# Sixteen-head perceiver in twelve stages: the last two of eight row blocks of every norm go from VectorE to GpSimd

## Chip, cores and metric

The kernel runs on one core of a Trainium2 chip. The metric is the device time of one launch in microseconds (us). Engines are named as in the profile: PE is TensorE, PEld its weight loads, DVE is VectorE, ACT is ScalarE, POOL is GpSimd, SP is SyncE, which only issues DMAs here.

## What is computed

The reference is a stack of four layers. Each has a cross attention, a self attention of a different kind and a feed-forward part of a different kind (top-2 experts with capacity, wave attention with a GELU block, top-4 and top-8 gated experts). Every one of the twelve stages adds its result to x (16 x 64 tokens, 128 features, float32) and begins with a layer norm without gain or shift:

```python
def _layernorm(x, axis=-1, eps=1e-05):
    m = jnp.mean(x, axis=axis, keepdims=True)
    v = jnp.var(x, axis=axis, keepdims=True)
    return (x - m) / jnp.sqrt(v + eps)
...
    x = x + _L0_xattn_ref(_layernorm(x, axis=-1), ctx_1024, L0_xattn_W, L0_xattn_b)
    x = x + _L0_attn_ref(_layernorm(x, axis=-1), ...)
...
    x = x + _L3_ffn_ref(_layernorm(x, axis=-1), ...)
```

Stage 1 (the self attention of layer 0) has a second norm behind its output, and stage 4 (wave attention) has two norms of its own, so there are fifteen norms, numbered 0 to 14.

## The kernel before

All tokens are in SBUF as x[128, 8, 128]: 1024 tokens in eight blocks (t = 0 to 7) of 128 tokens, a token per partition. Each engine has one program, written out stage by stage, and the engines meet at counting semaphores. There is no scheduler: what stands in a program is done in that order, and a wait holds back all that stands behind it on its engine.

A norm is spread over four engines:

- **DVE**, `dve_norm` (lines 253 to 270). For each half of four blocks: four `bn_stats` (L257), four `bn_aggr` (L260) and one add of eps (L262), which counts up `stats_ready`. Then, again for each half, DVE waits for `rstd_ready` and normalises the four blocks with one `tensor_scalar` each (L267: subtract the mean, multiply by rstd, both read per partition). Each block of a published norm counts up `rows_ready`.
- **POOL**, `pool_rstd` (lines 272 to 276). For each half it waits for `stats_ready` and raises four columns of the variance to the power -0.5 (L275), which counts up `rstd_ready`.
- **PE**, `pe_turn` (lines 283 to 297). In eleven of the thirteen turns it first runs idle matmuls (L281), which only keep it working. Then it waits for each block and transposes it into bank 6 or 7 (L293). A small idle matmul stands behind each of the first three transposes. After each half it counts up `turned`.
- **ACT**, `act_turn` (lines 299 to 306). It copies each turned half into xnt (L304, or L306 with a gain and a shift), which counts up `xnt_ready`. The stage's projections (L309, the helper of nearly all matmuls) read xnt.

Two of the fifteen norms are not published: norm 2 (in `dve_la`, L596, xi into xi, eps 1e-12) and norm 5 (in `dve_wave`, L1805, x into xi). There no transpose follows. DVE itself goes on with the whole of xi, in L598 and in the `bn_stats` of norm 6.

POOL's program (lines 2356 to 2382) holds the powers in the order of the norms. Between them stands what else it does: the indirect DMAs of the routed stages (L814, L821), the spread heads of the attention stages (L1155 to L1168, L1287 to L1297, L1461, L1464, L1447, L1668, L1671), and the picks of the last stage (L2150, `pool_f3`), which are copies of 128 x 128 elements.

Of the kernel before, what the change touches and what calls it, by code (L numbers as in the profile page):

```python
# [18 lines left out]
ALU = mybir.AluOpType  # L19
# [8 lines left out]
T = N // 128  # L28
# [134 lines left out]
def perceiver(nc, xin, ctx_cols, ctx_rows, weights, rows, biases, l0f, l1f, l2f, l3f, cf, cb, ci, out):  # L163
    F_AT, F_COLUMNS = places([(k, v.shape[1]) for k, v in const_columns().items()])
    B_AT, B_COLUMNS = places([(k, v.shape[1]) for k, v in const_bf_columns().items()])
    with ExitStack() as ctx:
        def sb(name, shape, dt=F32):
            return ctx.enter_context(nc.sbuf_tensor(name, shape, dt))

        def sem(name):  # L170
            return ctx.enter_context(nc.semaphore(name))


        x = sb("x", [128, T, D])
        marked = sb("marked", [128, T, D + 2])
        xn = marked[:, :, 0:D]
        xi = sb("xi", [128, T, D])
# [11 lines left out]
        moments = sb("moments", [128, T, 2])  # L189
        variance = sb("variance", [128, T])  # L190
        rstd = sb("rstd", [128, T])
# [23 lines left out]
        def cst(name):  # L215
            at0, width = F_AT[name]
            return cfs[:, at0:at0 + width]
# [9 lines left out]
        def bank(i):  # L227
            return ps[:, i, :]
# [15 lines left out]
        stats_ready = sem("stats_ready")  # L244
        rstd_ready = sem("rstd_ready")
        rows_ready = sem("rows_ready")
        turned = sem("turned")
        xnt_ready = sem("xnt_ready")

# [3 lines left out]
        def dve_norm(dve, n, src, dst, eps, publish=True):  # L253

            for h in range(2):
                for t in range(4 * h, 4 * h + 4):
                    dve.bn_stats(stats[:, t, :], src[:, t, :])  # L257
                dve.drain()
                for t in range(4 * h, 4 * h + 4):
                    last = dve.bn_aggr(moments[:, t, :], stats[:, t, :])  # L260
                dve.drain()
                dve.tensor_scalar(variance[:, 4 * h:4 * h + 4], moments[:, 4 * h:4 * h + 4, 1], eps, None,  # L262
                                  ALU.add).then_inc(stats_ready, 1)
            for h in range(2):
                dve.wait_ge(rstd_ready, 2 * n + h + 1)
                for t in range(4 * h, 4 * h + 4):
                    last = dve.tensor_scalar(dst[:, t, :], src[:, t, :], moments[:, t, 0:1], rstd[:, t:t + 1],  # L267
                                             ALU.subtract, ALU.mult)
                    if publish:
                        last.then_inc(rows_ready, 1)  # L270

        def pool_rstd(pool, n):
            for h in range(2):
                pool.wait_ge(stats_ready, 2 * n + h + 1)
                pool.tensor_tensor(rstd[:, 4 * h:4 * h + 4], variance[:, 4 * h:4 * h + 4], minus_half[:, 4 * h:4 * h + 4],  # L275
                                   ALU.pow).then_inc(rstd_ready, 1)

        def pe_idle_work(pe, count, width=512):

            for _ in range(count):  # L280
                pe.matmul(bank(7)[:, 0:width], cstb("identb"), cstb("causal")[:, 0:width], start=True, stop=True)  # L281

        def pe_turn(pe, m, src, norm=None, pauses=None):
            if norm is not None:
                for signal, value, count in [(None, 0, 8)] if pauses is None else pauses:
                    if signal is not None:
                        pe.wait_ge(signal, value)
                    pe_idle_work(pe, count)
                pe.wait_ge(stats_ready, 2 * norm + 1)
                pe_idle_work(pe, 4)  # L290
            for t in range(T):
                pe.wait_ge(rows_ready, T * m + t + 1)
                last = pe.transpose(bank(6 + t // 4)[:, t % 4 * 128:t % 4 * 128 + 128], src[:, t, :], cst("ident"))  # L293
                if t % 4 == 3:
                    last.then_inc(turned, 1)
                elif norm is not None and t < 4:
                    pe_idle_work(pe, 1, 128)
# [190 lines left out]

        def pe_la(pe, stage, m):
            pe_turn(pe, m, xn, 1)  # L490
            pe.wait_ge(w_loaded[stage], 16)
            for h in range(2):
# [50 lines left out]

        def dve_la(dve, norm):
            dve_norm(dve, norm, x, xn, 1e-5)

            dve.wait_ge(la_q, 2)
# [219 lines left out]
        def pool_clear(pool):  # L767
            pool.memset(slots[:, 2:4, :], 0.0).then_inc(zeros_set, 1)
# [40 lines left out]
        def pool_routed(pool, r):  # L809
            if r.n == 0:  # L810
                pool.wait_ge(cleared, 64)
            pool.wait_ge(rt_slots, 2 * r.n + 1)
            for c in range(2 * T):
                pool.indirect_dma_start(r.sent, bass.IndirectOffsetOnAxis(ap=row_to[:, c:c + 1], axis=0),  # L814
                                        marked[:, c % T, :], None).then_inc(rt_sent, 16)
            pool.wait_ge(rt_slots, 2 * r.n + 2)
            for e in range(8):
                s = e % 4
                pool.wait_ge(rt_rows, 8 * r.n + e + 1)
                for i in range(2):  # L820
                    pool.indirect_dma_start(r.made, bass.IndirectOffsetOnAxis(ap=row_made[:, 2 * e + i:2 * e + i + 1], axis=0),  # L821
                                            result(s)[:, 128 * i:128 * i + 128], None).then_inc(rt_made[s], 16)
                if r.pairs and e % 2:
                    c = 16 + e // 2
                    pool.indirect_dma_start(r.made, bass.IndirectOffsetOnAxis(ap=row_made[:, c:c + 1], axis=0),
                                            result(s - 1)[:, 256:384], None).then_inc(rt_made[s], 16)
# [1528 lines left out]
        @block.gpsimd  # L2355
        def _(pool):
            pool.memset(minus_half[:, :], -0.5).then_inc(half_set, 1)
            pool.wait_ge(half_set, 1)
            pool_clear(pool)
            pool_rstd(pool, 0)  # L2360
            pool_rstd(pool, 1)
            pool_rstd(pool, 2)
            pool_rstd(pool, 3)
            pool_routed(pool, r0)
            for st in range(3, STAGES):
                if st == 4:
                    for n in range(5, 8):
                        if n == 7:
                            pool_wave(pool)
                        pool_rstd(pool, n)  # L2370
                    continue
                pool_rstd(pool, 4 if st == 3 else st + 3)
                if st == 3:
                    pool_l1x(pool)
                if st == 5:
                    pool_routed(pool, r1)
                if st in (7, 10):
                    pool_self(pool, st)
                if st == 9:
                    pool_l3x(pool)  # L2380
                if st == 11:
                    pool_f3(pool)
# [148 lines left out]
```

## Time and profile before

| | |
|---|---|
| median of 3 runs | 1037.51 us (1036.02 to 1038.04) |
| profiled execution, its own time | 1038.61 us |
| its span, first to last instruction | 1036.8 us |
| PE busy | 812.9 us (78%) |
| DVE busy | 641.8 us (62%) |
| ACT busy | 324.3 us (31%) |
| POOL busy | 256.0 us (25%) |
| mean granted TensorE clock | 0.893 of full speed |

The span is one profiled execution; 1.8 us of its time lie around the span. An engine's busy time says how much it does, and not whether anything waits for it. That is read from the chain that ended last and from the timeline of one stretch. A line of the timeline gives start, duration, engine, line of the kernel, operation, what it writes and reads, and how many instructions were merged. In brackets stands how long the engine had been idle before, and what ended that.

### The profile page before, as it was taken

The numbers are of one execution on the slowest core, as the hardware profiler recorded it, in microseconds if no ns is written. First come the engines' busy times: TensorE is split into PE (matmuls) and PEld (weight loads), VectorE is DVE, ScalarE is ACT, GpSimd is POOL, SyncE is SP. The second block draws the span as 40 slices with busy tenths as digits, with TensorE's granted clock in tenths as the row PEclk, the third lists the DMA queues.
The fourth block names the chain that finished last, engine by engine and source line by source line (L and its number), as shares of the span: only waits on it lengthen the run. The fifth ranks groups of instructions, "written<-read, shape, count | busy, mean of one in ns | idle before, by whom it ended". The sixth has DMA issues, their size and how long they took to land.

```text
span 1036.8 us, 18082 instructions
## 1 busy us (share of the span) xinstructions
PE 812.9 (78%) x6610; PEld 517.7 (50%) x6610; DVE 641.8 (62%) x1780; ACT 324.3 (31%) x741; POOL 256.0 (25%) x345
## 2 busy tenths in 40 slices
PE   6862786559585610999689889999997998997997
PEld 3431572234163400676446556666664665645664
DVE  4672127977678471232689787777776667975444
ACT  3100334945216100322225212222224972521221
POOL 1015234740170005033036100000004643610000
PEclk9995897988988655799889999999998998988999
DMA  9321430000000301230100111111101000000110
GB/s 367 155 82 34 114 99 1 2 2 0 0 3 0 122 0 42 82 117 24 44 1 3 40 31 38 38 38 38 38 15 32 3 3 2 3 1 24 39 31 28
DMA packets 26681, 44.91 MB, mean 43 GB/s; under 512 B 3632, under 2 KB 21424, under 8 KB 25584
## 3 DMA queue, kind: packets, MB, share of 16 engines
q1 hardware_dynamic: 24432, 39.43, 11.4%
q0 software_dynamic: 2176, 4.49, 1.3%
q8 instruction: 47, 0.77, 0.3%
q14 instruction: 26, 0.21, 0.1%
HBM read 34.41 MB, written 9.51 MB: 42 GB/s over the span
## 4 chain that ended last, share of the span: by engine, by line
PE 53%; DVE 18%; POOL 8%; ACT 6%; issue 6%; DVEq 5%; DMA 2%; SPq 0%; ACTq 0%; POOLq 0%
PE ps L309 49%; ACT e L1376 3%; POOL sent L814 3%; DVE big L1609 2%; POOL work L1168 2%; PE ps L293 2%; DVEq L1606 1%; DVE stats L257 1%; POOL big L1155 1%; DVEq L1616 1%; DVE e L2003 1%; PE ps L281 1%; POOL rstd L275 1%; DVE moments L260 1%; DVE work L1447 1%
## 5 line engine op out<-in xcount | busy, mean ns | idle before, releaser
L309 PE MATMUL ps<-xnt,slots 128*128 128x512 f32 x424 | 201.4, 600 | 0.3 <-DVE k L2231 0.2
L309 PEld LDWEIGHTS ps<-slots,big 128*128 128x128 f32 (+1 forms) x1168 | 150.5, 191 | 58.8 <-issue 39.8
L309 PE MATMUL ps<-slots,big 128*128 128x128 f32 (+1 forms) x1168 | 154.6, 279 | 8.4 <-DVE big L2125 5.2
L275 POOL TENSOR_TENSOR rstd<-variance,minus_half 128x4 f32<-128x4 f32 x30 | 30.7, 1023 | 372.5 <-DVE variance L262 372.5
L281 PE MATMUL ps<-cbs 128*128 128x512 bf16 (+1 forms) x245 | 65.3, 391 | 72.0 <-DMA sent<-marked,row_to 44.1
L309 PEld LDWEIGHTS ps<-xnt,slots 128*128 128x128 f32 x424 | 73.8, 193 | 57.2 <-issue 55.3
L1938 ACT ACTIVATE work<-ps 128x512 f32<-128x512 f32 x72 | 42.9, 597 | 146.5 <-PE ps L309 146.5
L1023 DVE SCALAR_TENSOR_TENSOR x<-ps,gcol,x 128x128 f32<-128x128 f32 x288 | 81.1, 344 | 6.6
L2125 DVE TENSOR_TENSOR big<-work,ps 128x512 f32<-128x512 f32 x72 | 49.5, 688 | 45.5 <-ACT work L1938 45.1
L281 PEld LDWEIGHTS ps<-cbs 128*128 128x128 bf16 x245 | 24.9, 110 | 103.0 <-DMA sent<-marked,row_to 26.3
L309 PE MATMUL ps<-big,work 64*128 64x128 f32 (+2 forms) x320 | 58.7, 463 | 17.5 <-POOL work L1671 4.6
L309 PE MATMUL ps<-work,slots 128*128 128x320 f32 (+1 forms) x192 | 56.5, 440 | 1.8 <-ACT work L885 0.7
L821 POOL DMA_INDIRECT made<-e,row_made x32 | 30.7, 959 | 85.7 <-DVE e L965 57.7
L309 PE MATMUL ps<-xnt,wsb 128*128 128x512 f32 x100 | 47.5, 623 | 2.1 <-ACT xnt L304 1.1
L814 POOL DMA_INDIRECT sent<-marked,row_to x32 | 31.1, 971 | 68.8 <-DVE row_to L933 59.7
L304 ACT COPY xnt<-ps 128x512 f32<-128x512 f32 x22 | 12.6, 587 | 107.0 <-PE ps L293 107.0
L2214 ACT ACTIVATE work<-ps 128x512 f32<-128x512 f32 x34 | 20.3, 597 | 80.6 <-PE ps L309 80.6
L309 PEld LDWEIGHTS ps<-work,slots 128*128 128x128 f32 x192 | 35.9, 198 | 17.7 <-issue 7.2
L309 PE MATMUL ps<-et,work 128*32 128x64 f32 x1536 | 38.0, 231 | 7.0 <-POOL work L1168 5.9
L977 DVE TENSOR_TENSOR big<-work,ps 128x320 f32<-128x320 f32 x32 | 15.6, 488 | 43.0 <-ACT work L894 42.7
L309 PEld LDWEIGHTS ps<-big,work 64*128 64x128 f32 x320 | 26.6, 210 | 29.0 <-issue 13.1
L2315 DVE TENSOR_TENSOR work<-work,ps 128x512 f32<-128x512 f32 x26 | 17.9, 688 | 34.7 <-ACT work L2214 34.7
(336 smaller groups left out, 1448.8 us busy)
## 6 DMA issues: line engine op xcount, KB each, us to landing
slots<-in_l2f SPq DMA_DIRECT2D x36, 192.0 KB, 2.4
slots<-in_l1f SPq DMA_DIRECT2D x8, 768.0 KB, 4.2
slots<-in_l0f SPq DMA_DIRECT2D x8, 514.0 KB, 4.1
slots<-in_l3f SPq DMA_DIRECT2D x17, 192.0 KB, 2.4
made<-slots SPq DMA_DIRECT2D x2, 1024.0 KB, 15.6
et<-made SPq DMA_DIRECT2D x16, 128.0 KB, 2.6
v<-sent SPq DMA_DIRECT2D x6, 260.0 KB, 3.5
sent<-slots SPq DMA_DIRECT2D x1, 1300.0 KB, 15.3
```

Of the source, the lines that this page charges most:

```text
L275: pool.tensor_tensor(rstd[:, 4 * h:4 * h + 4], variance[:, 4 * h:4 * h + 4], minus_half[:, 4 * h:4 * h + 4], ALU.pow).then_inc(rstd_ready, 1)
L281: pe.matmul(bank(7)[:, 0:width], cstb("identb"), cstb("causal")[:, 0:width], start=True, stop=True)
L293: last = pe.transpose(bank(6 + t // 4)[:, t % 4 * 128:t % 4 * 128 + 128], src[:, t, :], cst("ident"))
L309: return pe.matmul(o, lhs, rhs, start=start, stop=stop)
L814: pool.indirect_dma_start(r.sent, bass.IndirectOffsetOnAxis(ap=row_to[:, c:c + 1], axis=0), marked[:, c % T, :], None).then_inc(rt_sent, 16)
L821: pool.indirect_dma_start(r.made, bass.IndirectOffsetOnAxis(ap=row_made[:, 2 * e + i:2 * e + i + 1], axis=0), result(s)[:, 128 * i:128 * i ...
L1023: return dve.scalar_tensor_tensor(x[:, t, :], src, gate, x[:, t, :], ALU.mult, ALU.add)
L1168: pool.tensor_tensor(l1_values[:, s, :].rearrange("p (j h d) -> p j h d", j=4, d=HD), v[:, b, :].rearrange("p (h d) -> p h d", d=HD).unsqu ...
L1376: last = act.activation(exps[:, s, S * i:S * i + S], bank(2 * s + i // 4)[:, i % 4 * S:i % 4 * S + S], ACT.Exp, bias=low[:, s, i:i + 1], s ...
L1609: dve.tensor_tensor(less[:, s, 0:512].rearrange("p (r i c) -> p r i c", r=2, c=L), sc, top.unsqueeze(3).to_broadcast([128, 2, 4, L]), ALU. ...
L1938: act.activation(silus[:, s % 2, :], bank(2 * (s % 2)), ACT.Silu).then_inc(f.silu, 1)
L2125: dve.tensor_tensor(h_at(s % 2, 0), silus[:, s % 2, :], bank(2 * (s % 2) + 1), ALU.mult).then_inc(f2.h, 1)
```

## The change

In `dve_norm` the second half is two blocks long instead of four: DVE normalises blocks 0 to 5. POOL normalises blocks 6 and 7 with the same operation, directly behind its second power and a wait for that power's own count. It counts them on a new semaphore, `last_rows`. PE waits for `rows_ready` at blocks 0 to 5 (six per published norm now) and for `last_rows` at blocks 6 and 7; the table `NORM_OF_TURN` leaves out the two norms that are not published. DVE ends every norm with a wait for `last_rows`. The callers of `pool_rstd` name source and target where these are not x and xn.

```diff
+        last_rows = sem("last_rows")
+        NORM_OF_TURN = [0, 1, 3, 4, 6, 7, 8, 9, 10, 11, 12, 13, 14]
...
             for h in range(2):
                 dve.wait_ge(rstd_ready, 2 * n + h + 1)
-                for t in range(4 * h, 4 * h + 4):
+                for t in range(4 * h, 4 * h + 4 - 2 * h):
                     last = dve.tensor_scalar(dst[:, t, :], src[:, t, :], moments[:, t, 0:1], rstd[:, t:t + 1],
                                              ALU.subtract, ALU.mult)
                     if publish:
                         last.then_inc(rows_ready, 1)
-
-        def pool_rstd(pool, n):
+            dve.wait_ge(last_rows, 2 * n + 2)
+
+        def pool_rstd(pool, n, src=None, dst=None):
+            src, dst = x if src is None else src, xn if dst is None else dst
             for h in range(2):
                 pool.wait_ge(stats_ready, 2 * n + h + 1)
                 pool.tensor_tensor(rstd[:, 4 * h:4 * h + 4], variance[:, 4 * h:4 * h + 4], minus_half[:, 4 * h:4 * h + 4],
                                    ALU.pow).then_inc(rstd_ready, 1)
+            pool.wait_ge(rstd_ready, 2 * n + 2)
+            for t in (6, 7):
+                pool.tensor_scalar(dst[:, t, :], src[:, t, :], moments[:, t, 0:1], rstd[:, t:t + 1],
+                                   ALU.subtract, ALU.mult).then_inc(last_rows, 1)
...
             for t in range(T):
-                pe.wait_ge(rows_ready, T * m + t + 1)
+                if t < 6:
+                    pe.wait_ge(rows_ready, 6 * m + t + 1)
+                else:
+                    pe.wait_ge(last_rows, 2 * NORM_OF_TURN[m] + t - 5)
...
-            pool_rstd(pool, 2)
+            pool_rstd(pool, 2, xi, xi)
...
-                        pool_rstd(pool, n)
+                        pool_rstd(pool, n, x if n == 5 else xi, xi if n == 5 else xn)
```

The program of POOL from its start to the first indirect DMA (xn is a part of `marked`). Before:

```order
L2357 MEMSET minus_half 128x8
L768 MEMSET slots 128x3072 [waits half_set]
L275 ISA
L275 TENSOR_TENSOR rstd<-variance,minus_half 128x4 [waits stats_ready] x8
L814 DMA sent<-marked,row_to 4096x130 [waits rt_slots,cleared]
```

And now:

```order
L279 TENSOR_TENSOR rstd<-variance,minus_half 128x4 [waits stats_ready] x2
L283 TENSOR_SCALAR marked<-x,moments,rstd 128x128 [waits rstd_ready]
L283 TENSOR_SCALAR marked<-x,moments,rstd 128x128
L279 TENSOR_TENSOR rstd<-variance,minus_half 128x4 [waits stats_ready] x2
L283 TENSOR_SCALAR xi<-xi,moments,rstd 128x128 [waits rstd_ready]
L283 TENSOR_SCALAR xi<-xi,moments,rstd 128x128
L279 TENSOR_TENSOR rstd<-variance,minus_half 128x4 [waits stats_ready] x2
L283 TENSOR_SCALAR marked<-x,moments,rstd 128x128 [waits rstd_ready]
L283 TENSOR_SCALAR marked<-x,moments,rstd 128x128
L825 DMA sent<-marked,row_to 4096x130 [waits rt_slots,cleared]
```

Behind each pair of powers two blocks of 128 x 128 are put in, the first behind a wait for the power just ahead of it.

DVE at norm 2, whose blocks nobody transposes. Before:

```order
L262 TENSOR_SCALAR variance<-moments 128x4
L267 TENSOR_SCALAR xi<-xi,moments,rstd 128x128 [waits rstd_ready]
L267 TENSOR_SCALAR xi<-xi,moments,rstd 128x128 x3
L267 TENSOR_SCALAR xi<-xi,moments,rstd 128x128 [waits rstd_ready]
L267 TENSOR_SCALAR xi<-xi,moments,rstd 128x128 x3
L598 TENSOR_TENSOR xi<-xi,rsb 128x1024
L600 TENSOR_TENSOR x<-x,xi 128x1024
```

And now:

```order
L264 TENSOR_SCALAR variance<-moments 128x4
L269 TENSOR_SCALAR xi<-xi,moments,rstd 128x128 [waits rstd_ready]
L269 TENSOR_SCALAR xi<-xi,moments,rstd 128x128 x3
L269 TENSOR_SCALAR xi<-xi,moments,rstd 128x128 [waits rstd_ready]
L269 TENSOR_SCALAR xi<-xi,moments,rstd 128x128
L609 TENSOR_TENSOR xi<-xi,rsb 128x1024 [waits last_rows]
L611 TENSOR_TENSOR x<-x,xi 128x1024
```

Two blocks are gone from DVE, and its next instruction, which reads all of xi, waits for POOL's count.

PE at the turn of norm 1. Before:

```order
L293 MATMUL ps<-cfs,marked 128x128 [waits rows_ready]
L281 MATMUL ps<-cbs 128x128
L293 MATMUL ps<-cfs,marked 128x128 [waits rows_ready]
L281 MATMUL ps<-cbs 128x128
L293 MATMUL ps<-cfs,marked 128x128 [waits rows_ready] x5
L309 MATMUL ps<-xnt,wsb 128x512 [waits xnt_ready,w_loaded1]
L309 MATMUL ps<-xnt,wsb 128x512 [waits xnt_ready]
```

And now:

```order
L304 MATMUL ps<-cfs,marked 128x128 [waits rows_ready]
L289 MATMUL ps<-cbs 128x128
L304 MATMUL ps<-cfs,marked 128x128 [waits rows_ready] x3
L304 MATMUL ps<-cfs,marked 128x128 [waits last_rows] x2
L320 MATMUL ps<-xnt,wsb 128x512 [waits xnt_ready,w_loaded1]
L320 MATMUL ps<-xnt,wsb 128x512 [waits xnt_ready]
```

The number and the order of PE's instructions are the same; the last two transposes wait for another semaphore. In PE's order all eight transposes stand ahead of the first projection.

## Rows read from the trace of the kernel before

**Rows 1.** The page: span, and each engine's busy time and instructions.

```profile
span 1036.8 us, 18082 instructions
PE 812.9 (78%) x6610; PEld 517.7 (50%) x6610; DVE 641.8 (62%) x1780; ACT 324.3 (31%) x741; POOL 256.0 (25%) x345
```

**Rows 2.** The page: the chain that ended last, by engine and by line.

```profile
PE 53%; DVE 18%; POOL 8%; ACT 6%; issue 6%; DVEq 5%; DMA 2%; SPq 0%; ACTq 0%; POOLq 0%
PE ps L309 49%; ACT e L1376 3%; POOL sent L814 3%; DVE big L1609 2%; POOL work L1168 2%; PE ps L293 2%; DVEq L1606 1%; DVE stats L257 1%; POOL big L1155 1%; DVEq L1616 1%; DVE e L2003 1%; PE ps L281 1%; POOL rstd L275 1%; DVE moments L260 1%; DVE work L1447 1%
```

**Rows 3.** Line L293: what ended PE's idle time before transposes (us, times).

```profile
  DVE marked L267: 19.7, 28
```

**Rows 4.** Timeline at norm 10, all engines (start us, us, engine, line, operation).

```profile
522.29 0.17 DVE L262 TENSOR_SCALAR variance<-moments 128x4 f32<-128x4 f32 x1
522.37 2.36 DVE L267 TENSOR_SCALAR marked<-x,moments,rstd 128x128 f32<-128x128 f32 x8
522.54 1.03 POOL L275 TENSOR_TENSOR rstd<-variance,minus_half 128x4 f32<-128x4 f32 x1 [0.47 <-DVE variance L262]
523.90 0.59 ACT L304 COPY xnt<-ps 128x512 f32<-128x512 f32 x1 [7.18 <-PE ps L293]
524.39 0.34 DVE L267 TENSOR_SCALAR marked<-x,moments,rstd 128x128 f32<-128x128 f32 x1
524.95 2.32 PE L309 MATMUL ps<-xnt,wsb 128*128 128x512 f32 x5
```

**Rows 5.** The chain that ended last, at norm 10 (start us, us, what).

```profile
523.61 0.36 DVE marked L267
524.01 1.10 PE ps L293 x4
```

**Rows 6.** POOL: the power by form (busy, mean ns), then its timeline from 532 us.

```profile
L275 POOL TENSOR_TENSOR rstd<-variance,minus_half 128x4 f32<-128x4 f32 x30 | 30.7, 1023 | 372.5 <-DVE variance L262 372.5
...
532.02 0.40 POOL L1464 TENSOR_TENSOR work<-q,cfs 128x128 f32<-128x128 f32 x1
532.38 0.62 POOL L1461 TENSOR_TENSOR big<-k,cfs 128x256 f32<-128x256 f32 x1
```

**Rows 7.** Timeline at norm 14, DVE and POOL, and the chain where the gates are ready.

```profile
913.81 2.35 DVE L267 TENSOR_SCALAR marked<-x,moments,rstd 128x128 f32<-128x128 f32 x8
914.97 1.09 POOL L2150 CAST pair_pick<-cfs 128x128 bf16<-128x128 f32 x4
915.75 0.31 POOL L2150 CAST pair_pick<-cfs 128x128 bf16<-128x128 f32 x1
...
942.77 1.02 ACT gate_cols L2209
```

**Rows 8.** Timeline at norm 2, DVE: the end of its blocks and what follows.

```profile
61.98 2.35 DVE L267 TENSOR_SCALAR xi<-xi,moments,rstd 128x128 f32<-128x128 f32 x8
64.41 1.23 DVE L598 TENSOR_TENSOR xi<-xi,rsb 128x1024 f32<-128x1024 f32 x1
```

**Rows 9.** Timeline at norm 0, then the chain at norms 9 and 12.

```profile
13.74 1.04 PE L293 MATMUL ps<-cfs,marked 128*128 128x128 f32 x8
...
503.69 3.41 PE ps L281 x8
...
508.67 0.14 issue
...
782.46 4.43 PE ps L309 x34
```

**Rows 10.** Timeline at the longest instruction of L1461, DVE and POOL.

```profile
537.86 1.22 DVE L1596 TENSOR_TENSOR x<-x,rsb 128x1024 f32<-128x1024 f32 x1
538.02 1.53 POOL L1461 TENSOR_TENSOR big<-k,cfs 128x256 f32<-128x256 f32 x1 [4.66 <-DVE v L1595]
```

**Rows 11.** Lines L561 and L548: the same DVE operation from SBUF and from PSUM.

```profile
L561 DVE TENSOR_SCALAR et<-big x1: 694/694/694, 40.3 to 40.3; 128x1024 f32<-128x1024 f32 x1
L548 DVE TENSOR_SCALAR e<-ps,bsb x1: 1283/1283/1283, 34.4 to 34.4; 128x1024 f32<-128x1024 f32 x1
```

## The prediction

> **What bounds the kernel now.** First the page. PE is busy for 78% of the span, DVE for 62%, POOL for 25% [rows 1]: POOL has room, but a share of busy time does not say who is waited for. So next the chain that ended last: 53% of it lies on PE and 18% on DVE, and the lines of a norm (L257, L260, L275, L293) have 1 or 2% each [rows 2]. A norm is short, but it stands alone at the head of each stage: nothing else can run on PE until x is whole and normalised. What PE loses there is seen at its transposes: it sat idle for 19.7 us, 28 times, until a block of DVE was ready [rows 3].
>
> Then one norm in detail. I take norm 10; the others show the same durations within 0.02 us. DVE's second variance ends at 522.46, POOL's second power runs from 522.54 to 523.57, and DVE's eight blocks run from 522.37 to 524.73 [rows 4]. The chain goes through the second power, then a DVE block at 523.61 (block 4, 0.03 us behind the power's end), then the transposes [rows 5]. From 523.61 to 524.39, where the last block starts, are three steps of 0.26 us, though each block is shown with 0.34 us: neighbours overlap. PE has to wait at each of these steps, and starts the first projection (L309) at 524.95, that is 0.22 us behind the end of block 7 [rows 4]. So in a plain norm **the end of block 7 sets the time at which the stage begins**: 1.16 us behind the end of the second power.
>
> **The change, part by part.**
>
> *DVE* loses two blocks in each of fifteen norms, 2 x 0.26 us, and gets a wait for POOL in their place. Blocks 4 and 5 keep their place, so block 5 ends at 523.61 + 0.26 + 0.34 = 524.21. Behind the new wait stand DVE's biases and first evictions of the stage. In the published norms these need PE's output or are not on the chain; only norms 2 and 5 put DVE itself behind it, with L598 starting 0.08 us after the last block's end (61.98 + 2.35 = 64.33) [rows 8] and likewise the `bn_stats` of norm 6.
>
> *POOL* gets two `tensor_scalar` of 128 x 128, with a subtraction, a multiplication and two operands per partition. It waits first for the count of its own power. I give this wait the same 0.08 us as lie between DVE's variance and the power [rows 4], so block 6 starts at 523.65. **The price of this operation on POOL is the unknown on which everything rests**; the trace has no such row. The nearest rows:
> - a copy of 128 x 128: four in 1.09 us with the last shown as 0.31, so a step of (1.09 - 0.31) / 3 = 0.26 us [rows 7]. Block 7 would end at 523.65 + 0.26 + 0.31 = 524.22, 0.51 us earlier than now. This is the low end.
> - a multiplication of two tensors of 128 x 128: 0.40 us, the next instruction starting 0.36 us behind it [rows 6]. Block 7 would end at 524.41, 0.32 us earlier.
> - the power: 1.02 us for only four columns [rows 6], which shows that on POOL arithmetic can cost much more than the data. Two of these give 525.69, 0.96 us later than now. This is the high end.
>
> I take a step of 0.40 and a duration of 0.44 us: near the multiplication, whose two wide inputs weigh about what one wide and two narrow ones do, and a little more for the second operation. Block 7 then ends at 523.65 + 0.84 = 524.49, **0.24 us earlier** than 524.73.
> The Trainium skill, GPSIMD Engine Reference, section 7, gives some 102 cycles to each read command that does not overlap the one before; with two narrow reads at 1.2 GHz added to the copy's step that would be an estimate of 0.26 + 0.17 = 0.43 us, a gain of 0.18 us in a norm and 2.2 us in all. No row here shows it.
>
> There is a cap on the gain. PE's first projection needs ACT's copy of the first half, which ends at 523.90 + 0.59 = 524.49 [rows 4], and at norm 9 the chain shows 0.14 us between such a copy and the projection [rows 9]. So it can't start before 524.63: at most 0.32 us are to be had where a projection follows, however fast POOL is.
>
> *PE* keeps its instructions; only two waits are changed. With block 7 at 524.49 its last transpose and the projection move up by 0.24 us.
>
> *Which norms.* Norm 0: block 7 is ready at 10.4 us, but PE transposes at 13.74 [rows 9], behind keys that wait for a DMA. This also hides anything that a first use of the operation on POOL might cost. Norm 9: PE is still in idle matmuls until 507.10 and then is the late one itself. Norm 12: PE works on keys until 786.89 [rows 9], and block 7 is ready at 786.54. These three gain nothing. The other ten published norms and norms 2 and 5 do: twelve.
>
> *What stands behind on POOL.* The queue after norm 14 holds the first copies of L2150, which run at 914.97 now [rows 7] and would run about 0.9 us later. PE needs them only when the gates have been copied, at 942.77 [rows 7]. At the other norms POOL sits idle afterwards. No DMA of SP's or POOL's queue starts at another point of the order.
>
> *Sum.* 12 x 0.24 = 2.9 us. I see no reason for the rest to swallow it: what follows each norm hangs on the projection. Profiled execution: 1038.6 - 2.9 = 1035.7. Its own time is 1.1 us above the median of 1037.5, so the median becomes **1034.6 us**. With the copy's price, capped at 0.32 in the ten and 0.51 in the two, 4.2 us less: 1033.3. With the power's, 12 x 0.96 = 11.5 us more: 1049.0.
>
> **The rivals.** A measurement of this kernel can tell about 0.2%, 2.1 us, from no change; over twelve norms that is 0.17 us each.
>
> *Even.* POOL's two blocks take as long as DVE's four did. That happens if step and duration together are 1.08 us, about 0.54 us a block; between 0.91 and 1.25 us the difference is within 0.2%. Only 0.05 to 0.1 us a block separate this from my value, and the trace has no row of this operation. I give it 0.24, with a time of 1037.5. In it I count also that the gain is made in the norms and lost behind them, for which I see nothing.
>
> *Slow blocks on POOL.* The last block comes later than now, PE waits at its last two transposes and DVE behind its wait. It decides from 0.63 us a block. At 0.8 us block 7 ends at 523.65 + 1.6 = 525.25, 0.52 us later, 12 x 0.52 = 6.2 us: 1043.7. For it speaks the power's row; against it that the power is not plain arithmetic, and a multiplication costs 0.40 us [rows 6]. 0.15.
>
> *The shared port.* POOL and DVE get in each other's way: blocks 4 and 5 of DVE and block 6 of POOL fall in the same 0.6 us. That there is such a conflict is shown: L1461 on POOL, 0.62 us elsewhere [rows 6], took 1.53 us when a DVE addition of two SBUF tensors ran from 537.86 to 539.08 [rows 10]. The blocks read one wide tensor, but DVE reads it fast: 694 ns for 1024 columns from SBUF against 1283 from PSUM [rows 11]. If they excluded each other, the order would be 4, 6, 5, 7, with 0.34 + 0.44 + 0.34 + 0.44 = 1.56 us from 523.61, so 525.17: 0.44 us late, 12 x 0.44 = 5.3 us: 1042.8. Against it: at norm 14 four copies of POOL run from 914.97 to 916.06 beside blocks 4 to 7 of DVE, and neither stretches. DVE's eight take 2.35 us as at norm 10, and the copies keep their 0.26 us [rows 4, 7]. 0.09.
> This is where a rule speaks against the change: the Trainium skill, SBUF — State Buffer, section "Who interferes with whom", lets a DVE `tensor_scalar` in its two-port mode hold the pair of ports shared with GpSimd for the whole instruction, the other engine being blocked until its end. By that rule 1042.8 would be the time; the rows of norm 14 do not agree with it, the row of L1461 agrees with its other half, on two SBUF inputs.
>
> **How the numbers follow.** Forecast 0.52, even 0.24, slow blocks 0.15, port 0.09. Faster by over 0.2%: 0.52. Within: 0.24. Slower: 0.24. The range goes from the capped best, 1033.3, less about 1 us for how the runs shown spread, 1032.4, up to 1042.0, which takes in the even case and slow blocks of up to about 0.73 us; what it leaves out is the upper half of the two slow cases, about 0.12, and little below. The likeliest case alone lies between 1032.4 and 1035.4.
>
> **What would show it.** In the new profile: POOL's line L283 with 0.36 to 0.5 us a block and a step of 0.05 less; block 6 starting within 0.1 us of the second power's end; the first projection 0.2 to 0.3 us sooner behind that end than the 1.38 us of now; DVE's blocks 4 and 5 with 0.34 us as before; norms 0, 9 and 12 unchanged; POOL in place of DVE as what ends PE's idle time at the last transposes. The prediction is wrong if a block costs over 0.5 us on POOL, if L269 or L283 are stretched where they overlap (the port), or if the norms end sooner and the stages behind them don't.

## The result and the profile after

The change makes the kernel slower: 1045.73 us median of 7 runs against 1036.02 us of the kernel before, ratio 1.0103, 95% interval 1.0075 to 1.0132. A second time, beside other kernels, it was 1.0089 (1.0061 to 1.0118). The forecast was 1034.6 us, the range 1032.4 to 1042.0.

The page of the changed kernel, in the order of [rows 1, 2]: span and busy times, then the chain that ended last.

```profile
span 1044.1 us, 18091 instructions
PE 815.4 (78%) x6610; PEld 518.4 (50%) x6610; DVE 634.7 (61%) x1750; ACT 323.5 (31%) x741; POOL 280.2 (27%) x375
...
PE 54%; DVE 18%; POOL 10%; DVEq 5%; issue 5%; ACT 4%; DMA 2%; ACTq 0%; SPq 0%; POOLq 0%
PE ps L320 51%; POOL sent L825 3%; DVE big L1620 2%; POOL marked L283 2%; DVE stats L259 2%; PE ps L1340 2%; DVEq L1617 2%; POOL work L1179 2%; POOL rstd L279 1%; POOL big L1166 1%; DVEq L1627 1%; DVE e L2014 1%; DMA v<-sent 1%; DVE moments L262 1%; DVE work L1458 1%
```

DVE lost 7.1 us of work, POOL gained 24.2 us. The new line L283 is in the chain with 2%: POOL's blocks are on the path. PE does the same 6610 matmuls and was busy 2.5 us longer.

The timeline of the changed kernel at norm 10, which answers to [rows 4], and the chain there, which answers to [rows 5]:

```profile
529.73 0.17 DVE L264 TENSOR_SCALAR variance<-moments 128x4 f32<-128x4 f32 x1
529.81 1.90 DVE L269 TENSOR_SCALAR marked<-x,moments,rstd 128x128 f32<-128x128 f32 x6
529.98 1.03 POOL L279 TENSOR_TENSOR rstd<-variance,minus_half 128x4 f32<-128x4 f32 x1 [0.44 <-DVE variance L264]
531.12 1.64 POOL L283 TENSOR_SCALAR marked<-x,moments,rstd 128x128 f32<-128x128 f32 x2
532.82 0.33 PE L304 MATMUL ps<-cfs,marked 128*128 128x128 f32 x1 [0.45 <-POOL marked L283]
532.98 1.03 PE L320 MATMUL ps<-xnt,wsb 128*128 128x512 f32 x2
...
531.02 0.09 issue
531.12 1.65 POOL marked L283 x2
532.77 0.04 issue
```

Up to the second power all is as before. Block 6 starts 0.11 us behind the power's end (531.01 to 531.12). Then two blocks take 1.64 us, not 0.84. The first projection starts at 532.98, 1.97 us behind the power's end, where it was 1.38 before: **0.59 us later**. The line of all L283 and the line of the transposes' waits (us, times) say the same for the whole kernel; the latter answers to [rows 3]:

```profile
L283 POOL TENSOR_SCALAR marked<-x,moments,rstd x22: 782/826/866, 9.3 to 924.2; 128x128 f32<-128x128 f32 x22
...
  DVE marked L269: 20.2, 34
  POOL marked L283: 11.6, 22
```

A block costs 0.78 to 0.87 us on POOL. These rows add up the idle time of PE and of PEld, which wait side by side: 31.8 us now where it was 19.7 [rows 3]. Of PE alone it is 10.0 us in 19 waits, where it was 6.2 us in 9. At norm 2, where no transpose follows, DVE is the one that waits; this answers to [rows 8]:

```profile
64.41 1.90 DVE L269 TENSOR_SCALAR xi<-xi,moments,rstd 128x128 f32<-128x128 f32 x6
67.46 1.22 DVE L609 TENSOR_TENSOR xi<-xi,rsb 128x1024 f32<-128x1024 f32 x1 [1.15 <-POOL xi L283]
```

I went through the fifteen norms in this way, by the start of the first projection (of DVE's next work at norms 2 and 5) behind the first variance, changed kernel against kernel before. Norms 3, 4, 7, 8, 10, 11, 13 and 14 are 0.58 to 0.60 us later each, norm 6 is 0.45, norms 2 and 5 are 0.61 and 0.62, and norms 0, 9 and 12 not at all. Norm 1 is 0.98 later, of which 0.39 is something else: DVE stands still in front of a `bn_stats`, in the chain as "issue" (28.41 us, duration 0.28):

```profile
28.41 0.28 issue
28.70 0.29 DVE stats L259
```

The sum is 7.4 us. But such stops are in the kernel before too, at norms 1 and 11, and there they lie just ahead of the first variance, where this count does not see them:

```profile
27.45 0.17 DVE L262 TENSOR_SCALAR variance<-moments 128x4 f32<-128x4 f32 x1 [0.33 <-issue]
...
579.25 0.17 DVE L262 TENSOR_SCALAR variance<-moments 128x4 f32<-128x4 f32 x1 [0.45 <-issue]
```

In the changed kernel the one at norm 1 has moved and the one at norm 11 is gone. Counted from each norm's first `bn_stats`, norm 1 is 0.71 us later and norm 11 only 0.21, and the sum is 6.8 us. The two profiled spans differ by 7.3 us (1044.1 and 1036.8), the medians by 9.7, the two ratios by 9.2 and 10.7 us of 1037. So lateness in the norms, 6.8 to 7.4 us, is about 70% of the loss, and 2 to 4 us have to come from elsewhere.

### The profile page after: what moved, and what is told of

It is laid out like the page before. It is cut to its first block, busy times and chain, and to the rows that moved or that the text cites. A ratio compares the mean times of both kernels' runs of the same rounds, so it can differ in the third digit from the quotient of the medians.

```text
span 1044.1 us, 18091 instructions
## 1 busy us (share of the span) xinstructions
PE 815.4 (78%) x6610; PEld 518.4 (50%) x6610; DVE 634.7 (61%) x1750; ACT 323.5 (31%) x741; POOL 280.2 (27%) x375
## 4 chain that ended last, share of the span: by engine, by line
PE 54%; DVE 18%; POOL 10%; DVEq 5%; issue 5%; ACT 4%; DMA 2%; ACTq 0%; SPq 0%; POOLq 0%
PE ps L320 51%; POOL sent L825 3%; DVE big L1620 2%; POOL marked L283 2%; DVE stats L259 2%; PE ps L1340 2%; DVEq L1617 2%; POOL work L1179 2%; POOL rstd L279 1%; POOL big L1166 1%; DVEq L1627 1%; DVE e L2014 1%; DMA v<-sent 1%; DVE moments L262 1%; DVE work L1458 1%
## 5 line engine op out<-in xcount | busy, mean ns | idle before, releaser
L320 PE MATMUL ps<-xnt,slots 128*128 128x512 f32 x424 | 203.6, 606 | 1.0 <-DVE k L2242 0.8
L320 PE MATMUL ps<-big,work 64*128 64x128 f32 (+2 forms) x320 | 55.8, 445 | 17.5 <-POOL work L1301 4.9
```

The costliest lines, as they stand in the source:

```text
L320: return pe.matmul(o, lhs, rhs, start=start, stop=stop)
```

## Experiments

Two theories at the outset. **Own price**: a `tensor_scalar` with two operands per partition costs POOL 0.8 us by itself, and the late last block is the loss. **Port**: it would cost about 0.45 us, and DVE's blocks 4 and 5 beside it make up the rest.

### What the operation costs on POOL, alone

In the kernel before, behind norm 0 and in a stretch in which DVE has nothing to do, POOL runs a list of its own into an unused buffer. Nothing of the computation is changed.

```diff
+        def pool_prices(pool):
...
+            pool.wait_ge(rows_ready, 8)
+            pool.tensor_scalar(o(0, 128), flat[:, 0:128], m, r, ALU.subtract, ALU.mult).then_inc(priced, 1)
...
+            pool.tensor_scalar(o(256, 256), flat[:, 0:256], m, r, ALU.subtract, ALU.mult).then_inc(priced, 1)
+            pool.tensor_scalar(o(512, 32), flat[:, 0:32], m, r, ALU.subtract, ALU.mult).then_inc(priced, 1)
+            pool.tensor_scalar(o(544, 128), flat[:, 0:128], m, None, ALU.subtract).then_inc(priced, 1)
...
+            pool.tensor_scalar(o(832, 128), flat[:, 0:128], 0.5, 2.0, ALU.subtract, ALU.mult).then_inc(priced, 1)
...
             pool_rstd(pool, 0)
+            pool_prices(pool)
```

> Behind norm 0, while DVE and PE's readers are idle, POOL runs eight tensor_scalar of its own into an unused buffer. In the changed kernel a block of 128 x 128 with two per-partition operands took 0.86 us with DVE working beside it. Theory 'own price': the same operation takes 0.80 to 0.87 us here too, with DVE idle. Rival 'port': it takes 0.40 to 0.50 us here, and the rest was DVE's doing. Of the parts: if the arithmetic per element is the price, 32 columns cost about a quarter and one operation instead of two clearly less; if a fixed cost per instruction (fetching two operands per partition) is, 32 columns cost nearly as much as 128, and immediates instead of operands make it cheap.

The timeline of POOL in that stretch:

```profile
10.45 0.79 POOL L285 TENSOR_SCALAR v<-x,moments,rstd 128x128 f32<-128x128 f32 x1 [1.27 <-DVE marked L269]
11.25 0.78 POOL L286 TENSOR_SCALAR v<-x,moments,rstd 128x128 f32<-128x128 f32 x1
12.02 1.21 POOL L287 TENSOR_SCALAR v<-x,moments,rstd 128x256 f32<-128x256 f32 x1
13.22 0.46 POOL L288 TENSOR_SCALAR v<-x,moments,rstd 128x32 f32<-128x32 f32 x1
13.67 0.59 POOL L289 TENSOR_SCALAR v<-x,moments 128x128 f32<-128x128 f32 x1
14.26 0.59 POOL L290 TENSOR_SCALAR v<-x,moments 128x128 f32<-128x128 f32 x1
14.83 0.35 POOL L291 TENSOR_SCALAR v<-x,moments 128x32 f32<-128x32 f32 x1
15.16 0.64 POOL L292 TENSOR_SCALAR v<-x 128x128 f32<-128x128 f32 x1
```

With DVE idle the block costs 0.79 us, against 0.83 in the mean in the changed kernel. So this is its own price. It has two parts. From 128 to 256 columns 0.43 us come on top, 3.3 ns a column, and 128 columns of that are 0.43 of the 0.79 us. The rest, 0.36 us, is there for each instruction. Neither expectation of one cause held. Constants instead of operands save 0.15 us (0.64), and one operation with one operand instead of two of each saves 0.20 (0.59).

### The same beside DVE

```diff
             dve_norm(dve, norm, x, xn, 1e-5)
             if not n:
+                flat = x[:, :, :].rearrange("p t d -> p (t d)")
+                for i in range(8):
+                    dve.tensor_scalar(big[:, 512 * i:512 * i + 512], flat[:, 0:512], 0.5, 2.0, ALU.subtract, ALU.mult)
...
+                for dst in (v[:, 0:8, :].rearrange("p b c -> p (b c)"), e[:, 1024:2048], et[:, 1024:2048]):
+                    dve.tensor_tensor(dst, flat, flat, ALU.add)
```

> Four POOL blocks (128 x 128, two operands per partition) beside eight DVE tensor_scalar of 512 columns from SBUF to SBUF, then four more beside three DVE additions of two SBUF tensors of 1024 columns. Theory 'own price': beside the tensor_scalar the blocks keep 0.78 to 0.90 us, and only the additions stretch a block, to over 1.2 us. Rival 'port': the tensor_scalar of DVE stretch POOL's blocks too, by 0.2 to 0.4 us each, or are stretched themselves from 0.43 us to over 0.8.

The timelines of DVE and of POOL:

```profile
10.22 2.77 DVE L462 TENSOR_SCALAR big<-x 128x512 f32<-128x512 f32 x8
13.10 1.27 DVE L466 TENSOR_TENSOR v<-x 128x1024 f32<-128x1024 f32 x1
14.30 1.21 DVE L466 TENSOR_TENSOR e<-x 128x1024 f32<-128x1024 f32 x1
15.44 1.21 DVE L466 TENSOR_TENSOR et<-x 128x1024 f32<-128x1024 f32 x1
...
10.41 3.25 POOL L285 TENSOR_SCALAR v<-x,moments,rstd 128x128 f32<-128x128 f32 x1 [1.26 <-DVE marked L269]
13.66 3.48 POOL L286 TENSOR_SCALAR v<-x,moments,rstd 128x128 f32<-128x128 f32 x1
17.14 1.22 POOL L287 TENSOR_SCALAR v<-x,moments,rstd 128x128 f32<-128x128 f32 x1
18.34 0.79 POOL L288 TENSOR_SCALAR v<-x,moments,rstd 128x128 f32<-128x128 f32 x1
```

Here my expectation was wrong by far. A POOL block that began beside eight DVE `tensor_scalar` of 512 columns ended only 0.67 us behind the last of them: 3.25 us instead of 0.79. The next was held up by the additions in the same way. DVE itself was hardly held up: eight in 2.77 us is about the half of 0.69 us each that [rows 11] has for twice the columns, and the first addition took 1.27 us instead of 1.21. **The conflict is real for plain `tensor_scalar` of DVE too, and POOL loses it** when DVE's instructions are long and follow each other without a gap. The rule of the Trainium skill (SBUF — State Buffer, "Who interferes with whom") is borne out as to which operations collide. By it, whoever issues first keeps the pair of ports for its whole instruction, and the other is fully blocked. These rows show no such blocking of DVE: POOL's first block ended 0.67 us behind the last `tensor_scalar` (12.99 to 13.66), nearly the whole of its 0.79; the first addition began at 13.10, within that time, and still took only 0.06 us more than the next. POOL's second block began at 13.66, ahead of the second addition at 14.30, and did not hold that one up either.

In the norm little of it is left: the first of the two blocks costs 0.87 us instead of 0.79, and the next experiment shows DVE's side. Why short blocks get by each other was not tried by itself. A DVE block of 128 columns comes only every 0.26 us. By the columns of [rows 11] (1024 in 0.69 us) its data take about a third of that, which would leave POOL most of the time.

### Two blocks that nobody waits for

The kernel before, with POOL running two blocks on data of its own behind each second power. All eight real blocks stay on DVE.

```diff
                                    ALU.pow).then_inc(rstd_ready, 1)
+            pool.wait_ge(rstd_ready, 2 * n + 2)
...
+            for t in range(2):
+                pool.tensor_scalar(spare[:, t, :], spare_in[:, t, :], spare_by[:, t, 0:1], spare_by[:, t, 1:2],
+                                   ALU.subtract, ALU.mult).then_inc(spared, 1)
```

> The kernel before, with POOL running two blocks per norm on data of its own behind the second power, for which nobody waits; DVE still normalises all eight. Theory 'own price, and lateness is the loss': no change, within 0.2% of before; DVE's blocks 4 to 7 keep their 0.26 us steps. Rival 'port': DVE's blocks 4 to 7 are stretched, the last one ends 0.2 to 0.6 us later, and 2 to 7 us are lost.

Measured: 1.0003 (0.9971 to 1.0035), no change. The timeline at norm 10, DVE and POOL:

```profile
522.18 2.41 DVE L271 TENSOR_SCALAR marked<-x,moments,rstd 128x128 f32<-128x128 f32 x8
...
523.49 1.68 POOL L285 TENSOR_SCALAR spare<-spare_in,spare_by 128x128 f32<-128x128 f32 x2
```

DVE's eight blocks end 0.05 us later (2.41 against 2.36 us). So POOL's work beside DVE costs next to nothing by itself; what costs is that PE and DVE wait for it.

### One block, and three

The same edit in both, with 7 or 5 as the first block of POOL:

```diff
-                for t in range(4 * h, 4 * h + 4 - 2 * h):
+                for t in range(4 * h, 4 * h + 4 - 1 * h):
...
-            for t in (6, 7):
+            for t in range(7, 8):
```

> POOL normalises blocks 5, 6 and 7, DVE blocks 0 to 4. Theory 'own price': POOL steps stay 0.79 us, 0.86 where DVE's block 4 lies beside; the last block ends 2.5 us behind the second power against 1.75 in the change and 1.16 before. Twelve norms at 1.38 us, norm 9 at 1.2 and norm 12 at 0.45 make about 18 us more than before (1.017), 9 to 10 more than the change. If the waits or the queue, not the price, are what costs, it is no more than 3 us slower than the change.

Three blocks: 1.0227 (1.0200 to 1.0254), 23.5 us. Its last block ends at 5.11 us behind the first variance, in the change it is 4.33, and 3.74 before. Summed over the norms by the projections it is 17.7 us late (17.0 counted from the first `bn_stats`), close to the 18 expected. That is again less than the 23.5 measured; what is over has grown from 2 to 4 us to about 6. Its mean clock is 0.884, in 4 runs.

> POOL normalises only block 7, DVE blocks 0 to 6. Theory 'own price': block 7 starts 0.1 us behind the second power and ends at 0.97 us, against 1.16 us behind it in the kernel before: twelve norms gain 0.19 us each, 2.3 us faster than before (0.2%). Rival 'port': the block takes about 0.45 us here, since only it meets DVE's blocks, and the gain is at its cap, 0.32 us, 3.8 us in all. If what costs is the additional waits or the clock, it is slower than before.

> One block on POOL, a second time. Its first trace shows that the projections start as in the kernel before (3.96 us behind the first variance): the ratio of 0.9969 then had nothing in the norms to stand on. If so, it is within 0.2% of before now. If the gain is real, it comes out at 0.995 to 0.998 again, and its mean granted clock is above that of before.

> One block on POOL, a third time, in a call of its own. Its norms are as long as those of before by the trace, and its two ratios were 0.9969 and 0.9938, with granted clocks of 0.898 and 0.902 against 0.895 and 0.896. If the kernel as such keeps the clock a little higher, the ratio is 0.993 to 0.998 and its mean clock at least 0.002 above that of before. If the two earlier results were chance, it is within 0.2% of before and the clocks agree within 0.001.

One block: 0.9969 (0.9946 to 0.9992), 0.9938 (0.9915 to 0.9960) and 0.9980 (0.9955 to 1.0005). By the first two it is the fastest of the kernels tried, over the three it is 2 to 6 us faster than before, and the third interval takes in 1. But it is not faster for the reason I gave. Timeline at norm 10, DVE, POOL and PE:

```profile
525.39 2.25 DVE L269 TENSOR_SCALAR marked<-x,moments,rstd 128x128 f32<-128x128 f32 x7
...
526.70 0.87 POOL L283 TENSOR_SCALAR marked<-x,moments,rstd 128x128 f32<-128x128 f32 x1
...
527.97 1.45 PE L320 MATMUL ps<-xnt,wsb 128*128 128x512 f32 x3
```

POOL's block ends at 527.57. DVE's seventh ends at 527.64, later than POOL's: seven blocks should take 2.10 us, eight less one step, and took 2.25. Behind it PE has two transposes to do, of blocks 6 and 7, where before it had one. The first projection starts 1.38 us behind the second power's end (526.59), exactly as before. At the norms with a projection next to nothing is gained: 0.10 us is lost at norm 8, and the 0.15 gained at norm 6 is not the block's doing, since the kernel before with small idle matmuls (below) has it too, with all eight blocks on DVE. Norms 2 and 5 gain 0.1 us each. Norms 11 and 14 show 0.38 and 0.25 us more behind the first variance, from stops of DVE; at norm 11 it is the stop that lay ahead of the first variance before. Counted from the first `bn_stats`, the norms behind norm 0 add up to 0.0 us in the first profile. What its runs do have is a higher granted clock: 0.898, 0.902 and 0.898 in the mean against 0.895, 0.896 and 0.895 of the kernel before, run beside it.

### The part that is not lateness: TensorE's clock

The granted clock is given with each run. Over 68 runs of the kernel before, in three series, the time falls by 0.77 us for each 0.001 of mean clock (a straight line, which takes up 56% of their variance). The changed kernel has 0.8900 in the mean of 7 runs and again of 11, and before has 0.895 to 0.896. By the line that would be 4.1 to 4.6 us, an estimate; with 6.8 us of lateness it makes about 11, and 9.2 to 10.7 were measured. So the clock is large enough for the rest, and the two shares are not known to better than 2 us. For one block the line gives 2 to 4 of its 2 to 6 us.

One place where it shows is behind norm 11. The four lines give the 37 us from norm 11 on (PE, PEld, DVE, ACT, POOL busy, then granted clock); in this order: the kernel before, the change, the change again, and `busy_wait`, the experiment below.

```profile
579.40:616.40 37.00, 31.37 (x144) 18.84 (x145) 28.48 (x112) 8.73 (x14) 2.04 (x2) 1.00 0.13 37
...
588.10:625.10 37.00, 32.09 (x123) 18.99 (x124) 25.68 (x102) 7.65 (x12) 3.71 (x4) 0.86 0.12 34
...
590.20:627.20 37.00, 32.05 (x122) 18.99 (x123) 25.67 (x103) 7.65 (x12) 3.71 (x4) 0.86 0.12 35
...
583.90:620.90 37.00, 32.35 (x145) 19.07 (x146) 27.67 (x108) 8.30 (x14) 3.70 (x4) 0.95 0.13 38
```

Before, the clock is granted in full there. Both profiles of the change have 0.86, and the stretch from norm 11 to norm 12 takes 207.5 us in both, against 203.4 before. With idle matmuls in the wait it is 0.95 and 204.2 us.

This is one place of several, and they do not all point the same way. Between the profile of before and that of the change, the stretches from the first projection to the next norm are 3.7 us longer behind norm 3 and 3.6 behind norm 11, but 1.7, 2.3, 2.8 and 1.5 us shorter behind norms 6, 12, 13 and 14. All together they cancel: this pair of profiles differs by about the lateness alone. That the clock adds 2 to 4 us stands on the medians and mean clocks of many runs, and on the next experiment.

```diff
                 elif norm is not None and t < 4:
                     pe_idle_work(pe, 1, 128)
+                elif norm is not None and t > 4:
+                    for _ in range(2 if t == 5 else 5):
+                        pe.matmul(bank(7)[:, 384:512], cstb("identb"), cstb("causal")[:, 0:128], start=True, stop=True)
```

> The changed kernel, with seven small idle matmuls on PE in the time in which it waits for POOL's blocks 6 and 7 (two of 128 columns before block 6, five before block 7), into columns that block 7 overwrites. The blocks come no sooner: 7.1 us stay. Theory 'clock': the mean granted clock goes back to the 0.895 of before, and 1 to 3 us of the loss come back against the changed kernel in the same call. Rival 'lateness alone': same time as the changed kernel within 1 us, or slower where the added matmuls stand ahead of block 7.

> The changed kernel itself, beside the next three on one chip. Theory 'own price': the last block ends 0.59 us later than before in each norm; twelve norms make 7.1 us, and the rest, up to the measured ratio of 1.0103, comes from TensorE's clock (mean granted clock 0.890 against 0.895 in the runs of before). So 1.007 to 1.012 here. A rival that has the whole loss in the lateness expects 1.007 and no difference of the clock.

Measured side by side: the changed kernel 1.0089 (1.0061 to 1.0118), with the idle matmuls 1.0018 (0.9996 to 1.0039). The blocks come as late as before (the second still ends 4.33 us behind the first variance), the mean clock is 0.900, and about 7 us are back, more than the 1 to 3 I expected and more than the 2 to 4 that lateness leaves. So the added matmuls lift the clock above what before has, and that hides most of the lateness; they do not undo it.

Then I asked whether norm 11 is the place. The same seven matmuls, at norm 11 alone:

```diff
+                elif norm is not None and norm == 11 and t > 4:
```

> The changed kernel, with the seven idle matmuls in the wait of norm 11 only. In two profiles of the changed kernel TensorE's clock is at half speed for about 10 us right behind norm 11, and the stretch from norm 11 to norm 12 takes 207.5 us against 203.4 before; with idle matmuls at every norm it took 204.2. Theory 'the wait lets the clock fall': here too the stretch takes 203.5 to 204.5 us, and the ratio to before is lower than the changed kernel's 1.0089 to 1.0103 by 0.003 (3.3 us), the other norms being as in the change. Rival 'the clock falls by chance': the stretch still takes about 207.5 us, or the ratio stays at 1.009 to 1.010.

Measured: 1.0101 (1.0059 to 1.0142). That theory is not borne out. The interval of these 6 runs is wide and just takes in the 1.006 to 1.007 that it expected, but the ratio is where the rival had it. The stretch from norm 11 to norm 12 did get shorter, 205.7 us against 207.5, half of what was expected. But in this profile the stretches behind norms 9, 10, 12, 13 and 14 are 1.1 to 1.8 us longer each than in the change's, the one behind norm 8 is 3.0 shorter, and the mean clock over the runs is again 0.8900. In this profile, what one place gains of the clock is lost at others. Only the same matmuls at eleven norms clearly moved the sum.

Last, the idle matmuls without the change, one behind each of the transposes of blocks 4, 5 and 6, in the kernel before and with one block on POOL:

```diff
+                elif norm is not None and 3 < t < 7:
+                    for _ in range(1):
+                        pe.matmul(bank(7)[:, 384:512], cstb("identb"), cstb("causal")[:, 0:128], start=True, stop=True)
```

> The kernel before, with one idle matmul of 128 columns on PE behind each of the transposes of blocks 4, 5 and 6, where PE waits 0.1 to 0.2 us for the next block. No block comes sooner. If small idle matmuls in the waits of a norm lift the clock by themselves, as the change with them suggests (0.900 against 0.890), this is faster than before by 1 to 4 us, with a mean granted clock of 0.898 or more. If they only repair waits as long as the change's, it is within 0.2% of before.

> One block on POOL, with the same idle matmuls as in busy_before. If what made one block on POOL faster (0.9969 and 0.9938) is the clock alone, this gives no more than it: 0.992 to 0.997. If both effects add, 0.990 to 0.994. If the added matmuls delay the last transposes, it is slower than one block alone by up to 1.5 us.

Measured: 0.9982 (0.9951 to 1.0013) with a mean clock of 0.901, and 0.9984 (0.9958 to 1.0011) with 0.898. Neither can be told from the kernel before. By the line above, 0.901 would have given 4 us and the ratio says 2, with an interval that takes in both. With one block the added matmuls bring nothing on top.

## Why the prediction was wrong

**The price of the block.** This is the step that failed: the term was mis-sized, 0.84 us for two blocks where the runs show 1.64. "I take a step of 0.40 and a duration of 0.44 us: near the multiplication": it is a step of 0.86 (0.79 alone) and 0.78 us for the last. The working put two narrow operands and one wide one on a level with two wide ones, and gave the second operation a few hundredths. The list of prices has 0.20 us for the second operation and its operand, and 3.3 ns a column for the two-operation form. The bounds were right: 0.26 and 1.02 us enclose it, and the rival "slow blocks on POOL" described what happened, from 0.63 us a block on, with 6.2 us at 0.8. It got 0.15 because I read the power's row as special, and the range cut it off at 0.73 us. With only a copy, a multiplication and a power to go by, the spread between 0.26 and 1.02 was wide open, and the break-even of 0.54 lay in its middle. It was 0.12 us a block above the 0.42 assumed, where the prediction says "0.05 to 0.1".

**The estimate from the Trainium skill** (GPSIMD Engine Reference, section 7) of 0.43 us leaned the same way. The measured step with DVE idle is 0.79: two constants in place of the operands save 0.15 us, near the 0.17 that it gave to the operands. What was missing was the arithmetic, 0.64 us for two operations without operands against 0.30 for a copy.

**The end of block 7 sets the start of the stage.** Right: with block 7 0.59 us later, the first projection is 0.59 us later at norms 3, 4, 7, 8, 10, 11, 13 and 14 and DVE's next work 0.61 and 0.62 at norms 2 and 5. What PE lost at its transposes was read too high, though: the 19.7 us of [rows 3] are PE and PEld together, and PE alone had sat idle for 6.2 us. No term of the sum hung on it.

**Which norms.** Right for norms 0, 9 and 12, which lost nothing. Of the twelve others, norm 6 lost only 0.45, since in the profile of before its last transposes ran at 1.2 GHz; in a second profile of the change, `change_again`, they do too, and it lost 0.59. 12 x 0.59 would be 7.1; the sum by norms is 7.4 us counted from the first variance, with the moved stop of DVE at norm 1, and 6.8 counted from the first `bn_stats`.

**The wait of POOL on its own count**: 0.08 expected, 0.11 found. **DVE's blocks 4 and 5**: block 5 was expected to keep 0.34 us; together the six take 1.90 us where six in steps as before would take 1.84. **POOL's queue behind**: nothing waited, as said.

**The port.** I gave it a chance as a rival of its own and rejected it by the copies at norm 14 [rows 7]. For the changed kernel that was right in size: 0.08 us on POOL and 0.05 on DVE a norm. As a statement about the chip it was too mild, as the 3.25 us block shows. And these small amounts weighed in the version with one block: 0.15 us at DVE's blocks, and PE's second transpose behind them, took the gain.

**"I see no reason for the rest to swallow it."** Not foreseen at all: with longer waits on PE the mean granted clock is lower (0.890, and 0.884 with three blocks, against 0.896), and the loss is 2 to 4 us larger than the lateness. That the clock makes this difference is argued from many runs, and the idle matmuls in the waits support it; that each wait by itself does it is not shown.

What stays open: which stretches at 1.2 GHz come with which waits. They shift from place to place between profiles of nearly the same program, and a repair at one place moved them to others. Also open is why one block on POOL keeps a higher clock than the kernel before, whose norms are as long; I can only say that it did in three series. And open are the stops of DVE of 0.2 to 0.5 us for which the profile names no cause. The kernel before has them ahead of the first variance of norms 1 and 11, the change behind it at norm 1, one block at norms 1, 11 and 14. They came at the same places in all profiles of one kernel, so they may hang on how the program lies; that was not tried by itself.

## What to carry to other kernels

Before work goes to another engine, measure the very instruction there: same operation, same operands, same width, alone and beside the neighbour. It takes one run behind some idle stretch of the kernel, and prices of "similar" rows were off by a factor of two here. Compute how many steps of the old engine the new one has to beat (here 4 x 0.26 us against a start of 0.1 plus 0.87 for one block and 0.79 for each further one): that gives one block as the most that can pay, and shows the gain to be too small for the neighbours' 0.05 to 0.15 us of interference. Count a norm from its first instruction, too: a stop of DVE that moved across the point from which I counted looked like 0.4 us of loss. And judge a wait on PE by the clock as well: compare the granted clocks over many runs before a difference of a few us is put down to what the edit meant to do.

## What the runs showed of the hardware

- POOL: `tensor_scalar` on 128 x 128 float32 costs 0.79 us with two operations and two operands per partition, 0.59 with one and one, 0.64 with two and constants. A copy of that size into bf16 costs 0.30 and a product of two tensors 0.40 us. The one-input form is thus dearer than the two-input product.
- A POOL block beside DVE instructions that follow each other without a gap ended only 0.5 to 0.7 us after the last of them: 3.25 and 3.48 us instead of 0.79, for `tensor_scalar` of 512 columns and for additions of two SBUF tensors of 1024. The first of DVE's additions lost 0.06 us. Beside blocks of 128 columns POOL lost 0.08 us and the two DVE blocks next to it 0.05 and 0.09 each, shown as 0.39 and 0.44 us instead of 0.34.
- Runs of one kernel differ by more than I had allowed for, 1030 to 1043 us over 68 runs, and over half of that variance goes with the mean granted clock, 0.77 us for 0.001.
